# VectorE's own shares queued behind the put-downs, and LayerNorm statistics taken by the stage that writes the residual

## The diff under test

In the first stage, `own_share(g, 0)` and `own_factors(g, 0)` move on VectorE from the head of the unit to behind `turn_out(g, 17)`.

bn_stats and bn_aggr of finished residual tiles are issued in the stage that writes them, into buffers that all stages share; the next `prenorm` makes only those that are missing. Of 16 tiles, the seven stages make 8, 12, 8, 12, 12, 12 and 12 ahead. The last pass of the dense experts' loop is unrolled for it.

```diff
+def tile_stats(dve, step, work, src, tiles):
+    st, mv = work["stats"], work["mv"]
+    for t in tiles:
         step.mark(dve.bn_stats(st[:, t, :], src[:, t, :]))
     dve.wait_ge(step.sem, step.n)
-    for t in range(tiles):
+    for t in tiles:
         step.mark(dve.bn_aggr(mv[:, t, :], st[:, t, :]))
+
+def early_stats(dve, step, early, x, tiles):
+    tile_stats(dve, step, early, x, tiles)
+    early["made"].extend(tiles)
+
+def ln_stats(dve, step, work, src, tiles, made=()):
+    ve = work["ve"]
+    tile_stats(dve, step, work, src, [t for t in range(tiles) if t not in made])
+    mv = work["mv"]
     dve.wait_ge(step.sem, step.n)
     return dve.tensor_scalar(ve[:, 0:tiles], mv[:, 0:tiles, 1], EPS, None, ALU.add)
...
             # l0_attention, VectorE
             def body(g, prev, nb):
                 u, more = g + 1, nb is not None
-                own_share(g, 0)
-                own_factors(g, 0)
                 if more:
                     composite_lo(u)
                 turn_out(g, 11)
...
                 turn_out(g, 15)
                 turn_out(g, 17)
+                own_share(g, 0)
+                own_factors(g, 0)
                 turn_out(g, 19)
...
             def last(b):
+                if b == NB - 1:
+                    early_stats(dve, Count(early_done), early, x, list(range(ST)))
...
             # l0_ffn; l2_attention has the same with out_added
             add(2)
+            dve.wait_ge(out_kept, 3)
+            early_stats(dve, Count(early_done), early, x, list(range(12)))
             add(3)
...
             # l1_attention
             finish(0)
             inverses(1)
+            dve.wait_ge(y_added, ST)
+            early_stats(dve, Count(early_done), early, x, [b * ST + it for b in range(2) for it in range(4)])
             finish(1)
...
             # experts_dense
-            with eng.Fori(1, NE // 2) as i:
+            with eng.Fori(1, NE // 2 - 1) as i:
                 for j in range(2):
                     body(i, j)
+            for j in range(2):
+                body(NE // 2 - 1, j)
...
                 def downf(g):
                     m = 4 * j + g
+                    if isinstance(i, int) and i == NE // 2 - 1 and j == 1 and g:
+                        dve.wait_ge(out_added, i * 8 + m)
+                        step = Count(early_done)
+                        step.n = 8 * (g - 1)
+                        early_stats(dve, step, early, x, list(range(4 * g - 4, 4 * g)))
                     dve.wait_ge(out_ready, i * 8 + m + 1)
...
             # expert_slots, behind each of the first three groups of additions
+                if g < 3:
+                    dve.wait_ge(added, 2 * g + 2)
+                    step = Count(early_done)
+                    step.n = 8 * g
+                    early_stats(dve, step, early, x, list(range(4 * g, 4 * g + 4)))
...
             # l3_mixer, behind each of the first three additions
+                    q = 2 * b + g
+                    if q < 3:
+                        dve.wait_ge(y_ready, q + 1)
+                        part = Count(early_done)
+                        part.n = 8 * q
+                        early_stats(dve, part, early, x, list(range(4 * q, 4 * q + 4)))
```

More of the change, by code:

```diff
@@ L48, in spread @@
     return ap.unsqueeze(len(ap.shape)).broadcast_to(shape)
-def ln_stats(dve, step, work, src, tiles, waits=None):
-    st, mv, ve = work["stats"], work["mv"], work["ve"]
-    for t in range(tiles):
-        if waits:
-            waits(t)
+def tile_stats(dve, step, work, src, tiles):
+    st, mv = work["stats"], work["mv"]
+    for t in tiles:
         step.mark(dve.bn_stats(st[:, t, :], src[:, t, :]))
     dve.wait_ge(step.sem, step.n)
-    for t in range(tiles):
+    for t in tiles:
         step.mark(dve.bn_aggr(mv[:, t, :], st[:, t, :]))
+def early_stats(dve, step, early, x, tiles):
[5 more added lines that the diff above has]
+    mv = work["mv"]
     dve.wait_ge(step.sem, step.n)
@@ L72, in ln_rstd, with ln_work @@
     step.then_wait(dve, dve.tensor_tensor(y[:, 0:tiles], y[:, 0:tiles], z[:, 0:tiles], ALU.mult))
-def ln_work(sb, name, tiles):
+def ln_work(sb, name, tiles, early=None):
     return {
-        "stats": sb(name + "_stats", [P, tiles, 6], F32), "mv": sb(name + "_mv", [P, tiles, 2], F32),
+        "stats": early["stats"] if early else sb(name + "_stats", [P, tiles, 6], F32),
+        "mv": early["mv"] if early else sb(name + "_mv", [P, tiles, 2], F32),
         "ve": sb(name + "_ve", [P, tiles], F32), "sd": sb(name + "_sd", [P, tiles], F32),
@@ L103, in scope, with prenorm @@
     return sb, pb, sem
-def prenorm(nc, name, x, xnT, ident, rounds=1, gamma=None, xn_keep=None, loads=(), gate=None, ahead=()):
+def prenorm(nc, name, x, xnT, ident, early, rounds=1, gamma=None, xn_keep=None, loads=(), gate=None, ahead=()):
     with ExitStack() as ctx:
@@ L110, in prenorm @@
         xn = xn_keep if xn_keep is not None else sb("xn", [P, TT, P])
-        work = ln_work(sb, name, TT)
+        work = ln_work(sb, name, TT, early)
+        made = tuple(early["made"])
+        early["made"].clear()
         bank = [pb(f"turned{n}", [P, 4, P]) for n in range(4)]
@@ L130, in _ @@
             for r in range(rounds):
-                ln_stats(dve, step, work, src, TT).then_inc(ve_ready, 1)
+                ln_stats(dve, step, work, src, TT, made if r == 0 else ()).then_inc(ve_ready, 1)
                 dve.wait_ge(root_ready, r + 1)
@@ L174, with l0_attention @@
 SCALE0 = DH ** -0.5
-def l0_attention(nc, d, x, xnT, ident, norm):
+def l0_attention(nc, d, x, xnT, ident, early, norm):
     with ExitStack() as ctx:
@@ L254, in l0_attention @@
         dve_step, dve_out, y_ready, y_kept = sem("dve_step"), sem("dve_out"), sem("y_ready"), sem("y_kept")
-        ve_ready, root_ready = sem("ve_ready"), sem("root_ready")
+        ve_ready, root_ready, early_done = sem("ve_ready"), sem("root_ready"), sem("early_done")
         ecol = [sum(SEQ - P * k for k in range(jt)) for jt in range(ST)]
@@ L1098, with l0_ffn @@
 HIDS, WORKS, AHEAD = 6, 6, 3
-def l0_ffn(nc, d, x, xnT, ident, norm):
+def l0_ffn(nc, d, x, xnT, ident, early, norm):
     F = d["f0_w1"].shape[1]
@@ L1126, in l0_ffn @@
         N = len(items)
+        early_done = sem("early_done")
         block = ctx.enter_context(nc.Block(no_gpsimd_drain=True))
@@ L1258, in _, with l1_attention @@
             down(N - 1)
-def l1_attention(nc, d, x, xnT, ident, norm):
+def l1_attention(nc, d, x, xnT, ident, early, norm):
     DI = d["a1_out"].shape[0]
@@ L1626, in dense_weights, with experts_dense @@
     return (up, down, b1, w_in), ahead
-def experts_dense(nc, name, kind, d, keys, x, xnT, cw, held):
+def experts_dense(nc, name, kind, d, keys, x, xnT, early, cw, held):
     upkeys, b1key, downkey = keys
@@ L1750, in _, with l2_attention @@
             experts(dve, body)
-def l2_attention(nc, d, x, xnT, ident, norm):
+def l2_attention(nc, d, x, xnT, ident, early, norm):
     NH = 16
@@ L1916, in _ @@
             add(2)
+            dve.wait_ge(out_added, 3)
+            early_stats(dve, Count(early_done), early, x, list(range(12)))
             add(3)
@@ L1925, with l2_moe @@
 BIG = 1 << BITS
-def l2_moe(nc, d, x, xnT, ident, norm):
+def l2_moe(nc, d, x, xnT, ident, early, norm):
     with ExitStack() as ctx:
@@ L1938, in l2_moe @@
         w_in, rows_set, y_set = sem("w_in"), sem("rows_set"), sem("y_set")
-        with ExitStack() as early:
-            wr, prio, same, pickrow = (early.enter_context(nc.sbuf_tensor("moe_" + n, [P, c], F32))
+        with ExitStack() as routing:
+            wr, prio, same, pickrow = (routing.enter_context(nc.sbuf_tensor("moe_" + n, [P, c], F32))
                                        for n, c in (("wr", NE), ("prio", NE), ("same", P), ("pickrow", NE)))
-            digits = early.enter_context(nc.sbuf_tensor("moe_digits", [P, 8], I32))
-            lg = early.enter_context(nc.psum_tensor("moe_lg", [P, TT, NE], F32))
+            digits = routing.enter_context(nc.sbuf_tensor("moe_digits", [P, 8], I32))
+            lg = routing.enter_context(nc.psum_tensor("moe_lg", [P, TT, NE], F32))
             norm(XR[0][:, :, 0:P], [(wr, d["f2_router"]), (prio, d["prio"].partition_broadcast(P)), (digits, d["digits"]),
@@ L1946, in l2_moe @@
             route_slots(nc, d, ident, lg, prio, digits, same, pickrow, XR, XS, source, home, W, rows, Y, w_in, rows_set, y_set)
-        expert_slots(nc, x, ident, XR, XS, source, home, W, rows, Y, w_in, rows_set, y_set)
+        expert_slots(nc, x, ident, early, XR, XS, source, home, W, rows, Y, w_in, rows_set, y_set)
 def route_slots(nc, d, ident, lg, prio, digits, same, pickrow, XR, XS, source, home, W, rows, Y, w_in, rows_set, y_set):
@@ L2170, in _, with expert_slots @@
             step.then_wait(dve, dve.scalar_tensor_tensor(home[:, :], number[:, :], -1.0, blank[:, :], ALU.add, ALU.add))
-def expert_slots(nc, x, ident, XR, XS, source, home, W, rows, Y, w_in, rows_set, y_set):
```

(26 more changed lines are left out.)

## The program it belongs to

```python
x = x + _L0_attn_ref(_layernorm(x), ...)    # 16 heads, causal, with two graph layers
x = x + _L0_ffn_ref(_layernorm(x), ...)
x = x + _L1_attn_ref(_layernorm(x), ...)
x = x + _L1_ffn_ref(_layernorm(x), ...)     # dense mixture of 8 experts
x = x + _L2_attn_ref(_layernorm(x), ...)
x = x + _L2_ffn_ref(_layernorm(x), ...)     # routed, two experts a row
x = x + _L3_attn_ref(_layernorm(x), ...)    # state-space mixer
x = x + _L3_ffn_ref(_layernorm(x), ...)     # routed, one expert a row

def _L0_attn_ref(x, gamma_in, Wq, Wk, Wv, gnn_w, gnn_b, lin_w, lin_b, Wo, gamma_out):
    ...
    attn = jax.nn.softmax(sim.astype(jnp.float32), axis=-1)
    out = jnp.einsum('bhij,bhjd->bhid', attn, v)
    adj = attn.reshape(b * HEADS, n, n)
    adj = jnp.clip(adj + jnp.eye(n, dtype=adj.dtype), 0.0, 1.0)
    deg = jnp.sum(adj, axis=-1, keepdims=True)
    feats = v.reshape(b * HEADS, n, DHEAD)
    for l in range(GNN_DEPTH):
        h = feats @ gnn_w[l] + gnn_b[l]
        h = jnp.einsum('bij,bjd->bid', adj, h) / deg
        feats = jax.nn.gelu(h + feats, approximate=False)
    ...
```

## The kernel as it stood

| | |
|---|---|
| time, median of 3 runs | 1899.44 us (1897.34 to 1900.21) |
| profiled execution | 1901.28 us, span 1899.5 us |
| mean granted TensorE clock | 0.875 of full speed |
| TensorE matmul, busy | 1440.9 us (76%) |
| VectorE, busy | 1236.0 us (65%) |
| ScalarE, busy | 912.5 us (48%) |
| GpSimd, busy | 791.0 us (42%) |

### One profiled run, no edit

How to read it: one execution, slowest core, us unless ns; L and a number is a source line. 1 busy time by engine, 2 the same in 40 slices (tenths; PEclk the granted TensorE clock), 3 DMA queues, 4 the chain that set the end, 5 groups by cost and what they waited for, 6 DMA issues and landing times. The chain is left out here.

```text
span 1899.5 us, 26892 instructions
## 1 busy us (share of the span) xinstructions
PE 1440.9 (76%) x8265; PEld 922.4 (49%) x8265; DVE 1236.0 (65%) x2921; ACT 912.5 (48%) x1871; POOL 791.0 (42%) x565
## 2 busy tenths in 40 slices
PE   2788998888988898888885896955339466767676
PEld 2455555555565555555562564634327322222466
DVE  4667666666556666666638643567653589999744
ACT  2666666666735675665634521322102175545234
POOL 1455555455515554445520010000014209999445
PEclk8999999999999999999997875977559778989868
DMA  1000000000000000000000000000701212322112
GB/s 55 7 7 6 0 6 6 6 6 6 1 6 7 7 0 6 6 6 6 0 1 13 7 1 7 17 15 2 221 13 33 66 44 89 105 87 85 47 48 84
DMA packets 42752, 53.71 MB, mean 28 GB/s; under 512 B 8561, under 2 KB 30218, under 8 KB 42418
## 3 DMA queue, kind: packets, MB, share of 16 engines
q1 hardware_dynamic: 39922, 47.10, 8.0%
q0 software_dynamic: 2752, 5.65, 1.2%
HBM read 43.08 MB, written 9.26 MB: 28 GB/s over the span
## 5 line engine op out<-in xcount | busy, mean ns | idle before, releaser
L372 POOL TENSOR_TENSOR l0a_A<-l0a_A,l0a_share 128x1024 f32<-128x1024 f32 (+6 forms) x128 | 218.8, 1710 | 180.6 <-DVE l0a_share L946 180.4
L490 ACT ACTIVATE l0a_A<-l0a_ring,l0a_low 128x512 f32<-128x512 f32 (+3 forms) x384 | 217.9, 578 | 102.0 <-DVE l0a_low L939 84.6
L697 PE MATMUL l0a_tr<-main_ident,l0a_A 128*128 128x128 f32 x1152 | 172.9, 290 | 61.4 <-DVE l0a_WL L917 37.4
L697 PEld LDWEIGHTS l0a_tr<-main_ident,l0a_A 128*128 128x128 f32 x1152 | 138.5, 149 | 105.7 <-issue 95.6
L936 DVE TENSOR_REDUCE l0a_low_part<-l0a_ring 128x2 f32<-128x1024 f32 (+3 forms) x128 | 130.5, 1021 | 87.9 <-PE l0a_ring L676 86.7
L951 DVE COPY l0a_E<-l0a_tr 128x512 f32<-128x512 f32 (+1 forms) x160 | 101.6, 635 | 113.8 <-PE l0a_tr L697 113.7
L2875 PE MATMUL mx_ysum<-mx_hst,main_ident 128*128 128x512 f32 x256 | 131.8, 648 | 41.2 <-POOL mx_hst L2994 33.5
L3009 POOL TENSOR_TENSOR mx_dBu<-mx_XI,mx_BB 128x1024 f32<-128x1024 f32 x64 | 139.5, 2208 | 48.8 <-DVE mx_DT L3049 48.8
L501 ACT ACTIVATE l0a_E<-l0a_tr 128x512 f32<-128x512 f32 (+1 forms) x160 | 89.9, 562 | 130.9 <-PE l0a_tr L697 130.9
L706 PE MATMUL l0a_agg<-l0a_E,l0a_F 128*64 128x512 f32 (+3 forms) x768 | 144.4, 498 | 0.7 <-ACT l0a_U L516 0.7
L2978 ACT ACTIVATE mx_dA<-mx_DT,mx_A 128x512 f32<-128x512 f32 x128 | 88.3, 690 | 96.0 <-DVE mx_hst L3097 95.9
(11 more groups left out here) (508 smaller groups left out, 3563.6 us busy)
## 6 DMA issues: line engine op xcount, KB each, us to landing
mx_BB<-mx_brows SPq DMA_DIRECT2D x32, 512.0 KB, 3.6
l0a_wp<-in_wqkv SPq DMA_DIRECT2D x17, 192.0 KB
moe_rows<-moe_XR SPq DMA_DIRECT2D x2, 1032.0 KB
moe_Wg<-in_f_wg SPq DMA_DIRECT2D x8, 256.0 KB, 5.6
moe_Wu<-in_f_wu SPq DMA_DIRECT2D x8, 256.0 KB, 5.7
moe_Wd<-in_f_wd SPq DMA_DIRECT2D x8, 256.0 KB, 5.9
moe_Y<-rt_zeros SPq DMA_DIRECT2D x2, 1024.0 KB, 10.6
e_back<-moe_Y SPq DMA_DIRECT2D x8, 256.0 KB, 4.4
```

The source lines that it names most:

```text
L372: pool.tensor_tensor(a, a, spread(share[:, it, 0:heads], [P, heads, w]), ALU.mult).then_inc(shared, 1)
L490: act.activation(A[:, it % 3, h, c0:c0 + n], pair(k % 2)[:, h, 0:n], ACT.Exp, bias=low[:, it, h:h + 1], accum_out=s).then_inc(exp_done, 1)
L697: mm = pe.transpose(tr[n % 2][:, at:at + P], A[:, it % 3, h, t * P:(t + 1) * P], ident[:, :])
```

## Expected

TensorE was taken to set the pace in first-stage units, and VectorE's statistics to hold up every other engine at prenorm heads. 1899.4 - 21 (move) - 15 (statistics) = about 1864 us, range 1847 to 1884.

## Timing with the edit

The edit saved 2.7% of the run time.

The changed kernel takes 1848.9 us (median, 1847.63 to 1849.6) against 1899.83 us: a ratio of 0.973, 95% interval 0.9713 to 0.9747, or 51 us less. The time lies in the predicted range, near its low end; the point forecast was 1864 us.

A forecast was written before the change was run, and what follows sets the result against it.

The forecast's parts named there:

- TensorE's stall behind WL: First-stage units: TensorE waits for WL behind the diagonal operations, 37.4 us in sum; moving them keeps about 21 us.
- some 16 us to return ahead of the aggregations: First-stage units: the moved operations cause a new stall of about 1 us at attend, counted as 15 x 1.1.
- the meeting with GpSimd: First diagonal operation took 1.93 us beside GpSimd, later ones 0.28; GpSimd idles at the new place, so some 2.7 us.
- The failed step: the clock: High end of the range: a denser TensorE gets a lower granted clock and loses some of the gain; no separate size.
- The early statistics: Prenorm heads: 76 tiles made ahead at 0.27 us each remove 20.7 us; three quarters, 15 us, counted.
- The way to the slow side: New place: diagonal operations meet GpSimd, take 4.6 us, delay put-down 19 over 1 us per unit; near 1905 us, slower 0.04.

## Afterwards

### Why the prediction was right in its direction and range, and 15 us too high

**Main cause.** At the old place the own shares waited out two GpSimd operations (1.93 and 1.36 us instead of 0.28 us each), so WL came late, TensorE stood still for about 3.1 us in the middle of a unit, and in most units its clock fell. Of the 51 us, about 38 us come from the own shares' move in the first stage and about 13 us from the early statistics (first stage's last addition 38.4 us earlier, the rest of the span 13.3 us shorter). Alone, the move made the kernel 39 us faster (1860.45 us) and the statistics 16 us (1883.54 us). The move's 38 us have two parts: TensorE idles 20.7 us less, and it is busy 17.7 us less for the same work, since its clock now seldom falls.

**TensorE's stall behind WL: right, and its amount right by compensation.** I expected 37.4 us of stalls to go and some 16 us to return ahead of the aggregations, 21 us kept. The net is 20.7 us of idle time. Both terms were larger. The 37.4 us were 12 waits of about 3.1 us, not 15 of 2.5; the waits at the same place in the other four units stand under other names, and all 16 together lost 54.1 us before and about 14 us after. Of these 40 us some 19 us came back: 11.3 us ahead of the aggregations, and 7.9 us ahead of the products that use the aggregations' result, which I had not counted.

**Why the old place cost so much: half said.** I named the meeting with GpSimd as a reason for a shorter run at the new place, 2.7 us expected and 2.4 us measured. I did not see that it was the reason for the stall as well. At the head of the unit VectorE has 2.53 us free until ScalarE has written WH. Nine one-input operations put there (1.83 us) cost nothing: 1847.69 us. Eight two-input operations of the own shares' form there cost 37.5 us more, because the first waits out a GpSimd multiplication (1.94 us instead of 0.28) and the second an addition (1.36 us). So it was not work ahead of WL as such, but work that GpSimd holds up. The two kinds differ in their outputs and the accumulator too, and the runs do not separate these in full. The Trainium skill, page "GPSIMD Engine Reference", section "1. Specifications", says that GpSimd shares its SBUF interfaces with VectorE and that instructions with two SBUF inputs contend; the trace agrees, with 1.94 us beside 1.89 us of GpSimd, and nine one-input operations undisturbed beside 1.90 us.

**The failed step: the clock.** The prediction had the clock only on the slow side, "a lower granted clock on a denser TensorE". It was the other way about: TensorE became denser (76% to 77% of the span) and its mean granted clock rose from 0.875 to 0.887. In or right behind the stalls in the middle of the units the granted clock fell to 0.50 of full speed (1.2 GHz) for some microseconds in 12 of 16 units, and a matmul of 0.39 us took 0.63 us. Length times lacking clock over the first stage was 30.0 us before and 8.4 us after. With useless matmuls put into the stall of the kernel before, own shares at the old place and WL as late as ever, the clock's lack fell to 5.8 us and the kernel took 1887.08 instead of 1900.04 us. So some 13 to 18 us hung on the clock, by this run and by the busy time. That is about what the forecast missed: in the first stage 38.4 us were gained where 21 us were forecast, 17.4 us more, and the statistics brought 1.7 us less. Why the clock stayed at 1.00 in three units with stalls as long is open. The Trainium skill, page "TensorE: Matmul & The Clock Gate", section "HAM oscillation — how this bites in real kernels", describes matmul bursts parted by waits that each begin again at half clock; the trace agrees in 12 of 16 units, with 0.50 around a wait of 3.09 us in the one shown, and not in the three whose waits of about 3.1 us left the clock at 1.00.

**The early statistics: right, a little less than counted.** I counted 15 of 20.7 us; 13.3 us are measured behind the first stage in the change, 16 us with the statistics alone. In the first feed-forward 12 tiles (2.42 + 0.91 us) went into a wait of 4.60 us, as forecast. In the second linear attention the last addition had waited only 1.76 us, so 3.3 us of statistics held it up: from the start of the two additions before it to the end of the statistics, 9.07 us became 7.50 us, a gain of 1.6 and not 3.3 us. In the other stages the gain was not read one by one.

**The way to the slow side did not come.** It needed GpSimd beside the own shares at the new place; there GpSimd had been idle for 8.14 us when the factors came, in the unit that starts its first own share at 245.08 us.

### What to carry to other kernels

Look at what the other engine does beside a slow instance of an operation that is otherwise quick: here 0.28 us became 1.93 us beside GpSimd, and a place in the order with free time was no longer free. When a stall of TensorE is removed, count the clock as well as the stall: in this kernel the clock was worth nearly as much as the idle time (17.7 and 20.7 us). Work that moves into a wait is free only up to the length of that wait, so each wait is read by itself.

### What was not expected of the hardware

Matmuls whose result nobody uses made the kernel 13 us faster, by keeping the granted clock at 1.00 in nearly all units across a wait for WL that stayed as long as before. And VectorE's bn_stats (one SBUF input) ran at the pace of the statistics elsewhere (1.83 us for nine, 2.42 us for twelve) beside a GpSimd multiplication that made one operation with two SBUF inputs last 1.94 us.
